# A recommender tower's cross layer: pair products packed into fewer rows, and split on every tile

## The edit

The 780 pairs are laid out anew: six tiles of 126 or 117 rows, made by other shifts, and a seventh tile of 30 leftover pairs. The seventh tile of the groups that are split holds these 30 rows three times (90 rows), in three roles: rows 0 to 29 keep the value, rows 30 to 59 and 60 to 89 get high and low parts by a factor of 0 or -1 from a new input `roles`, on the data and on the weights, so that one matmul gives the three products of the split. From group 4 on the six other tiles are split as well, the low part is written over the pairs, and the high part has two buffers. The leftovers have a factor of their own, loaded anew for each group, and SyncE writes ten pieces of x0 to DRAM for each group in place of four. GpSimd's fold works in place in `scaled` instead of in `both`.

```diff
-NS = (F0 + 1) // 2
-SPT = 3
-NK = -(-NS // SPT)
-PAIR_ROWS = [F0 * len(range(k, NS, NK)) for k in range(NK)]
+SHIFTS = [9, 30, 19, 20, 1, 2]
+FACTOR_START = [9, 6, 3, 0]
+TAIL = 9
+ROWS = 3 * F0 + TAIL
+NK = len(SHIFTS) + 1
+REST = NK - 1
+REST_RUNS = [(9, 18, 21), (9, 28, 11), (29, 9, 10)]
+NR = sum(n for *_, n in REST_RUNS)
+ROLES = 3
+FP32_ROWS = [ROWS] * 4 + [ROWS - TAIL] * 2 + [NR]
+PAIR_ROWS = [ROWS] * 4 + [ROWS - TAIL] * 2 + [ROLES * NR]
...
-SPLIT_FROM, SPLIT = 4, [0, 2, 4, 6]
-HIGH_BEFORE, LOW_BEFORE = 0, 1
-W1_SPLIT_IN = 6
+SPLIT_FROM, FULL = 4, [0, 1, 2, 3, 4, 5]
+SPLIT = FULL + [REST]
+HIGH_BEFORE, LOW_BEFORE = (0, 3), (1, 4)
+W1_SPLIT_IN, W1_LOW_IN = 6, GT * (SPLIT_FROM - 1) - 1
...
# SyncE
+            def load_rest_factor(group):
+
+                sp.wait_ge(*multiplied(group - 1, REST))
+                sp.dma_start(rest_factor[:], rest_of(group % 2, 0, slice(0, 512))).then_inc(rest_in, 16)
...
# GpSimd, fold(T)
-                if T > 0:
-                    pool.wait_ge(x2_ready, T)
-                nc.gpsimd.tensor_tensor(both[:], scaled[:, slot, :], added[:, slot, :], ALU.add).then_inc(joined, 1)
+                nc.gpsimd.tensor_tensor(scaled[:, slot, :], scaled[:, slot, :], added[:, slot, :], ALU.add
+                                        ).then_inc(joined, 1)
...
# TensorE, unit0()
+                nc.tensor.matmul(aux[0:NR, 0:n], pick[0], x0, start=True, stop=True).then_inc(shifted_full, 1)
+                nc.tensor.matmul(ybank[REST // 2][0:NR, 0:n], pick[1], x0, start=True, stop=True).then_inc(shifted_full, 1)
...
# TensorE, layer1(group, ks)
+                        pe.wait_ge(split_low, split + 1)
+                        if k == REST:
+                            pe.wait_ge(w1_rest_ready, 1)
+                            last = nc.tensor.matmul(l1bank[:], w1h[0:n, i, :], pairs_low[0:n, p, k, :],
+                                                    start=False, stop=True)
+                            continue
...
# ScalarE, tile(T)
-                    if n == HIGH_BEFORE and T in SPLIT_IN:
-                        high(*SPLIT_IN[T])
+                    if n in HIGH_BEFORE and HIGH_BEFORE.index(n) < len(SPLIT_IN.get(T, [])):
+                        high(*SPLIT_IN[T][HIGH_BEFORE.index(n)])
...
# VectorE, low(group, k)
+                if k == REST:
...
+                    nc.vector.scalar_tensor_tensor(out=pairs_low[0:n, group % 2, k, :], in0=h, scalar=roles[0:n, 0:1],
+                                                   in1=whole, op0=ALU.mult, op1=ALU.add).then_inc(split_low, 1)
+                else:
+                    nc.vector.tensor_tensor(pairs_low[0:n, group % 2, k, :], whole, h, ALU.subtract).then_inc(split_low, 1)
...
# VectorE, tile(T)
-                dve.wait_ge(joined, T + 1)
+                if T > 1:
+
+                    dve.wait_ge(x2_ready, T - 1)
...
-                    if n == LOW_BEFORE and T in SPLIT_IN:
-                        low(*SPLIT_IN[T])
+                    if n in LOW_BEFORE and LOW_BEFORE.index(n) < len(SPLIT_IN.get(T, [])):
+                        low(*SPLIT_IN[T][LOW_BEFORE.index(n)])
```

More of the change, by code:

```diff
@@ L19 @@
 TPC = NG * GT
-NS = (F0 + 1) // 2
-SPT = 3
-NK = -(-NS // SPT)
-PAIR_ROWS = [F0 * len(range(k, NS, NK)) for k in range(NK)]
-FACTOR_START = [-NK * j % F0 for j in range(SPT)]
-PER = SPT * F0 + NK - 1
-PERIODS = -(-PER // F0)
+SHIFTS = [9, 30, 19, 20, 1, 2]
[9 more added lines that the diff above has]
+PAIR_ROWS = [ROWS] * 4 + [ROWS - TAIL] * 2 + [ROLES * NR]
+PERIODS = 4
+PER = PERIODS * F0
+X0T_WRITES = PERIODS + 2 * len(REST_RUNS)
 VPAIRS = [0, 1, 3]
@@ L90 @@
     PPAIRS_IN.update({T0 - 2: (group, [2]), T0 - 1: (group, [4]), T0: (group, [5, 6])})
-SPLIT_IN = {T: (group, k) for T, (group, ks) in LAYER1_IN.items() for k in ks if group >= SPLIT_FROM and k in SPLIT}
+SPLIT_IN = {T: [(group, k) for k in ks if k in SPLIT] for T, (group, ks) in LAYER1_IN.items() if group >= SPLIT_FROM}
 LAST_L1 = {T: group for T, (group, ks) in LAYER1_IN.items() if ks[-1] == NK - 1}
@@ L152, in build @@
         wt1d, denseT, y = beside[64:64 + D, 0:512], beside[64:64 + D, 512:512 + B], beside[96:97, 0:B]
-        factor = sb("factor", [SPT * F0, 2, 512])
-        pairs = sb("pairs", [SPT * F0, 2, NK, 512])
+        factor = sb("factor", [ROWS, 2, 512])
+        rest_factor = sb("rest_factor", [ROLES * NR, 512])
+        with nc.sbuf_tensor("pairs", [ROWS, 2, NK, 512], fp32) as pairs:
+            pass
+        pairs_low = sb("pairs_low", [ROWS, 2, NK, 512], fp32r)
         x0pos = sb("x0pos", [128, 2, GT, FP])
@@ L158, in build @@
         x1l = sb("x1l", [M, 2, 512], fp32r)
-        w1 = sb("w1", [SPT * F0, NK, M])
+        with nc.sbuf_tensor("w1", [ROWS, NK, M], fp32) as w1:
+            pass
+        w1l = sb("w1l", [ROWS, NK, M], fp32r)
         w2h = sb("w2h", [M, F0, M], fp32r)
@@ L182, in build @@
         at_start = h1[:].rearrange("p k b -> p (k b)")
-        shift, shift_factor = at_start[:, 0:PER], at_start[:, PER:PER + SPT * F0]
+        shift, shift_factor = at_start[:, 0:PER], at_start[:, PER:PER + ROWS]
+        pick = [at_start[:, PER + ROWS + NR * side:PER + ROWS + NR * (side + 1)] for side in range(2)]
         unit_rows = h2[:].rearrange("p k b -> p (k b)")[:, 0:UNIT_GATHERS * D].rearrange("p (k d) -> p k d", d=D)
[L185 to L188, removed]
+        split_h = sb("split_h", [ROWS, 2, 512], fp32r)
+        w1h = sb("w1h", [ROWS, len(SPLIT), M], fp32r)
+        roles = sb("roles", [ROLES * NR, 2])
         ident = sb("ident", [128, 128])
@@ L266, in split_index, with split_products @@
             return (group - SPLIT_FROM) * len(SPLIT) + SPLIT.index(k)
+        def split_products(n):
+            return n // len(SPLIT) * len(FULL) + n % len(SPLIT) + 1
         def gram_rows(c):
@@ L293, in spread_unit @@
                     to_pairs(0, first, n)
+                    cols = slice(first * D, (first + n) * D)
+                    sp.dma_start(rest_factor[:, cols], rest_of(0, 0, cols)).then_inc(rest_in, 16)
             def to_pairs(group, first, n):
@@ L299, in to_pairs, with rest_of @@
                 for start in range(0, PER, F0):
[L300 to L303, removed]
+                    sp.dma_start(t["x0t"][p][start:start + F0, cols],
+                                 x0per[0:F0, p, some, :].rearrange("p b d -> p (b d)")).then_inc(x0t_in[p], 16)
+                for side in range(2):
+                    at = PER + side * NR
+                    for run in REST_RUNS:
+                        a, m = run[side], run[2]
+                        sp.dma_start(t["x0t"][p][at:at + m, cols],
+                                     x0per[a:a + m, p, some, :].rearrange("p b d -> p (b d)")).then_inc(x0t_in[p], 16)
+                        at += m
+                sp.wait_ge(x0t_in[p], from_unit1(group, 16 * X0T_WRITES))
                 for j, start in enumerate(FACTOR_START):
-                    sp.dma_start(factor[j * F0:(j + 1) * F0, p, cols], t["x0t"][p][start:start + F0, cols]
+                    m = min(F0, ROWS - j * F0)
+                    sp.dma_start(factor[j * F0:j * F0 + m, p, cols], t["x0t"][p][start:start + m, cols]
                                  ).then_inc(factor_in[p], 16)
-                for k in range(NK):
-                    sp.dma_start(pairs[0:PAIR_ROWS[k], p, k, cols], t["x0t"][p][k:k + PAIR_ROWS[k], cols]
+                for k, start in enumerate(SHIFTS):
+                    sp.dma_start(pairs[0:PAIR_ROWS[k], p, k, cols], t["x0t"][p][start:start + PAIR_ROWS[k], cols]
                                  ).then_inc(shifted_in[p][k], 16)
+                sp.dma_start(pairs[0:ROLES * NR, p, REST, cols], rest_of(p, 1, cols)).then_inc(shifted_in[p][REST], 16)
+            def rest_of(p, side, cols):
+                at = PER + side * NR
+                return t["x0t"][p][at:at + NR, cols].unsqueeze(0).broadcast_to([ROLES, NR, cols.stop - cols.start])
+            def load_rest_factor(group):
+                sp.wait_ge(*multiplied(group - 1, REST))
+                sp.dma_start(rest_factor[:], rest_of(group % 2, 0, slice(0, 512))).then_inc(rest_in, 16)
             def spread(group):
@@ L356, in _ @@
                 diagonal(group)
+                if group + 1 < NGROUPS:
+                    load_rest_factor(group + 1)
                 if group + 2 < NGROUPS:
@@ L385, in multiply_pairs @@
                 p = group % 2
-                pool.wait_ge(factor_in[p], from_unit1(group, 16 * SPT))
+                pool.wait_ge(factor_in[p], from_unit1(group, 16 * len(FACTOR_START)))
                 for k in ks:
@@ L389, in multiply_pairs @@
                     pool.wait_ge(shifted_in[p][k], from_unit1(group, 16))
-                    nc.gpsimd.tensor_tensor(pairs[0:n, p, k, :], pairs[0:n, p, k, :], factor[0:n, p, :],
-                                            ALU.mult).then_inc(ppairs_ready, 1)
+                    if k == REST:
+                        pool.wait_ge(rest_in, 16 * (group + 1))
```

(113 more changed lines are left out.)

52 lines of the change are left out of this document (30 added, 22 removed).

## The computation

```python
B, F0, D = 512, 39, 16;  CROSS = [128, 128, 128]
e = stack([tbl_f[ids[:, f]] for f in range(39)], axis=1)        # 512 x 39 x 16
x0 = xk = e
for W in (f0, f1, f2):                                          # layers 1, 2, 3
    z = einsum('bfd,bgd->bfgd', x0, xk).reshape(b, f * g, d)
    xk = einsum('bpd,pm->bmd', z, W);  outs.append(xk)
z = sum(concatenate(outs, axis=1), axis=-1)                     # 512 x 384
h = relu(concatenate([z, dense_ctx], axis=1) @ W_top1 + b_top1)
y = relu(h @ W_top2 + b_top2) @ W_top3
```

## The kernel as it stood

| | before |
|---|---|
| time, median of 3 runs (range) | 657.74 us (657.15 to 658.97) |
| the profiled execution: its time, its span | 657.96 us, 656.2 us |
| TensorE matmuls busy | 636.5 us (97%) |
| VectorE busy | 552.8 us (84%) |
| ScalarE busy | 507.4 us (77%) |
| GpSimd busy | 455.5 us (69%) |
| chain that ended last, by engine | TensorE 81%, VectorE 9%, GpSimd 4%, issue 3%, ScalarE 2%, DMA 1% |

### Its profile

One profiled execution on the slowest core, in us unless ns is written; L12 is line 12 of the kernel. 1 busy time (PEld: TensorE's weight loads), 2 busy tenths in 40 slices (PEclk: granted clock), 3 DMA queues, 4 the chain that ended last, 5 costly groups with the idle time before them and its releaser, 6 DMA issues.

```text
span 656.2 us, 11214 instructions
## 1 busy us (share of the span) xinstructions
PE 636.5 (97%) x2940; PEld 501.2 (76%) x2940; DVE 552.8 (84%) x1384; ACT 507.4 (77%) x1723; POOL 455.5 (69%) x416
## 2 busy tenths in 40 slices
PE   3989999999999999999999999999999999999998
PEld 1666757777778878788777888878777888888887
DVE  3798879799998988898899888979799898987880
ACT  1666758788888788788888878878887887878971
POOL 7775886979887786876878687777779774552320
PEclk9999999999999999999999999999999999999999
DMA  4654358231405050240504214050321405000000
GB/s 117 147 130 105 90 149 238 46 103 29 120 14 135 4 140 8 40 110 12 138 3 91 57 33 116 8 141 3 71 78 24 124 9 137 2 4 2 2 0 1
DMA packets 64909, 45.65 MB, mean 70 GB/s; under 512 B 36437, under 2 KB 47647, under 8 KB 64846
## 3 DMA queue, kind: packets, MB, share of 16 engines
q1 hardware_dynamic: 54335, 40.25, 23.1%
q0 software_dynamic: 5120, 1.32, 2.6%
q10 hardware_dynamic: 5391, 3.37, 1.8%
HBM read 38.47 MB, written 5.22 MB: 67 GB/s over the span
## 4 chain that ended last, share of the span: by engine, by line
PE 81%; DVE 9%; POOL 4%; issue 3%; ACT 2%; DMA 1%; DVEq 0%; POOLq 0%; ACTq 0%
PE ybank L555 18%; PE ybank L557 18%; PE ybank L556 18%; PE l1bank L514 7%; PE aux L603 5%; PE gbank L531 5%; DVE scaled L1040 4%; DVE added L1046 2%; PE l1bank L507 2%; PE l1bank L505 2%; PE l1bank L506 2%; ACT prod L790 1%; PE gbank L448 1%; POOL pairs L390 1%; POOL rows L379 1%
## 5 line engine op out<-in xcount | busy, mean ns | idle before, releaser
L790 ACT ACTIVATE prod<-ybank,x0pos 128x128 f32<-128x128 f32 x1536 | 416.9, 387 | 56.6 <-DVE added L1046 33.5
L555 PE MATMUL ybank<-w2h,x1h 128*128 128x512 f32 (+1 forms) x640 | 263.5, 412 | 3.9 <-DVE x1l L958 2.3
L557 PE MATMUL ybank<-w2h,x1l 128*128 128x512 f32 (+1 forms) x640 | 247.0, 386 | 0.0
L556 PE MATMUL ybank<-w2l,x1h 128*128 128x512 f32 (+1 forms) x640 | 246.7, 385 | 0.0
L1040 DVE SCALAR_TENSOR_TENSOR scaled<-ybank,x0pos,scaled 128x128 f32<-128x128 f32 x704 | 198.6, 341 | 49.5 <-PE ybank L557 49.3
L379 POOL DMA_INDIRECT rows<-in_table,ids x150 | 172.9, 1153 | 38.0 <-issue 33.4
L398 POOL TENSOR_TENSOR both<-scaled,added 128x512 f32<-128x512 f32 x63 | 81.7, 1297 | 124.3 <-DVE added L1046 124.2
L1046 DVE TENSOR_TENSOR added<-prod,added 128x512 f32<-128x512 f32 x192 | 155.5, 810 | 3.8 <-ACT prod L790 1.6
L555 PEld LDWEIGHTS ybank<-w2h,x1h 128*128 128x128 f32 x640 | 120.2, 188 | 37.2 <-DVE scaled L1040 8.1
L556 PEld LDWEIGHTS ybank<-w2l,x1h 128*128 128x128 f32 x640 | 120.3, 188 | 25.1
L557 PEld LDWEIGHTS ybank<-w2h,x1l 128*128 128x128 f32 x640 | 120.1, 188 | 23.4
(11 more groups left out here) (102 smaller groups left out, 389.2 us busy)
## 6 DMA issues: line engine op xcount, KB each, us to landing
pairs<-x0t SPq DMA_DIRECT2D x90, 234.0 KB
x0t<-x0per SPq DMA_DIRECT2D x45, 78.0 KB
factor<-x0t SPq DMA_DIRECT2D x45, 78.0 KB
gram<-in_f ACTq DMA_DIRECT2D x3, 832.0 KB, 6.1
rows<-in_table,ids POOLq DMA_INDIRECT x150
pairs<-x0t SPq DMA_DIRECT2D x15, 156.0 KB
x0diag<-x0pos SPq DMA_DIRECT2D x120, 10.0 KB
bounce<-rows SPq DMA_DIRECT2D x15, 80.0 KB, 1.6
```

What stands on the lines that cost most here:

```text
L555: nc.tensor.matmul(out, x1h[:, p, pos], high, start=True, stop=False)
L556: nc.tensor.matmul(out, x1h[:, p, pos], low, start=False, stop=False)
L557: nc.tensor.matmul(out, x1l[:, p, pos], high, start=False, stop=True).then_inc(y_ready, 1)
L790: done = nc.scalar.activation(prod[:, n % PRODS, j * M:(j + 1) * M], ybank[q % RING][:, j * M:(j + 1) * M], ACT.Copy, scale=x0pos[:, p, i, ...
```

## Expected

TensorE was taken to set the steady pace, with VectorE close behind. From 657.7 us, 11.4 us of TensorE work came off, 3.3 us of waits and 0.5 us at the start were added: 650.1 us, range 643.5 to 658 us.

## Timing with the edit

Run time went up by 13.3%.

The changed kernel takes 745.98 us (median of 4 runs, 740.91 to 750.23); the kernel before, beside it, 658.26 us (657.15 to 658.97). The ratio is 1.133, with a 95% interval of 1.126 to 1.141: it is slower by about 88 us. The profiled execution took 740.91 us, with a span of 739.2 us, 83.0 us more than the span before.

The account below looks back on a forecast made before the run.

Parts of the forecast that it names:

- the price of VectorE's shortage: Third tile of a group: VectorE gives out first, TensorE waits for banks, costing a quarter to a third of the gain, 3.3 us.
- The other new transfers are issued well ahead of use: New loads and copies beyond those at the start: claimed to be issued early enough, with no time added to the sum.
- TensorE's 0.95 us less per group: Steady part from group 4: six split products and one leftover matmul cut TensorE from 5.38 to 4.43 us per group.
- the forecast gain of 11.4 us: TensorE's saving of 0.95 us in each of twelve groups, taken to lie on the chain.
- The size of VectorE's new work: Each split group: three more subtractions of 745 ns on VectorE, 2.2 us.
- the 4.5 us of idle time: VectorE's idle time per group, from 12.9 us behind TensorE and 5.3 behind ScalarE in four groups; about 1.4 us left.
- The two more products of the first unit: Start of the kernel: two more matmuls on the chain, 0.43 us a product, put at 0.5 us with small copies.
- The slower case named ahead: VectorE and ScalarE become the limit; subtractions outlast idle time by over 1.2 us per group, about 661 us; slower: chance 0.12.

## Afterwards

### Why the prediction was wrong

Forecast were 650 us, within 643.5 to 658 us; measured were 745.98 us, against 658.26 us before.

**Main cause: where the second low part stands, not how much work it is.** The forecast took TensorE's work and VectorE's room as sums over a group, and put the price of VectorE's shortage at a quarter to a third of the gain, 3.3 us. That step failed: the wait that set the time was TensorE's for a single late operation, and no term of the sum held it. In a tile with two split products, VectorE subtracts the second low part before its step 4, behind a sum that needs ScalarE's fourth product, which stands behind the second cast; TensorE is at layer 1 after its ninth bank and comes there first. It waited 45.0 us in all, made no banks in that time, and VectorE then waited 69.7 us for banks in place of 53.0 us. With nothing changed but the place of the second cast (before ScalarE's second product) and of the second low part (before step 2), the kernel took 683.76 us: 62.2 us of the 87.7 us came back with the same operations, and TensorE's wait for low parts fell to 0.6 us. Some 18 us of the 62.2 are TensorE's clock, as an estimate: its mean was 0.965 in the change and 0.988 in this run. One step later than in the change, with the small load below out of the way, it took 789.89 us, against 735.38 us for the change's own place with that load out of the way; there the cast stayed where it was. In the kernel before a tile had one low part at most, before step 1, and no wait of TensorE for a low part is in its trace.

**"The other new transfers are issued well ahead of use": failed.** The small table of the roles, 126 rows of two numbers and an input of the change, was issued behind the loads for group 3 and landed at 117.1 us; VectorE needed it at 97.2 us and stood 19.93 us. Loading it at the head of the queue brought 10.6 us (735.38 us), and 7.3 us where the low part had already been moved (683.76 to 676.50 us); not the whole stall, because the loads of the next groups were late as well: VectorE then waited 5.5 us for pairs of group 4, and GpSimd 6.0 us for the leftovers' factor of group 3. SyncE issues six more writes to DRAM per group, 2.2 us in its queue, and some transfers more. Group 1 came 6.4 us later than before (3.5 to 6.4 us over the six traces with the new layout), and with both moves made (the table loaded first, the second cast and low part earlier) the way from group 1 to 4 still took 115.1 us against 104.7 us. That these 6.2 and 10.4 us (group 1 then came at 73.8 us) are the extra transfers is only argued from the waits in the trace; no run took them out.

**TensorE's 0.95 us less per group: the work did shrink, but the steady part didn't get faster.** A split product still took three matmuls of 0.23 to 0.24 us where it didn't wait, and the leftovers are one matmul. Yet with both moves made, groups 4 to 15 were 38.9 us apart against 38.7 us before, VectorE was busy 37.95 of 40 us, and it waited 0.9 us for TensorE in 160 us against 12.9 us before. Splitting only half of the tiles, which gives TensorE work back and takes three low parts from VectorE and three casts from ScalarE, made it 38.4 us and 670.31 us in all. So even in the better order the work off TensorE ate the whole of the forecast gain of 11.4 us, not a third of it; that VectorE is where it was lost, and not ScalarE, is read from the traces, in which ScalarE waited for VectorE's sums 83.5 us with both moves and 33.5 us before.

**The size of VectorE's new work: mis-sized.** It was taken as 3 x 745 ns = 2.2 us per group, at the mean of the kernel before. With both moves a low part took 986 ns on average and that of the leftovers 738 ns, so a group has 6 x 0.986 + 0.738 = 6.7 us in place of 4 x 0.745 = 3.0 us, 3.7 us more. VectorE's busy time as a whole grew less, as its sums got shorter: from 141.1 to 151.2 us of the 160 us from 200 us on, some 2.6 us per group, not far over the forecast. What the forecast had wrong beside it is the room: of the 4.5 us of idle time that it counted per group, the part in front of the scalings of ScalarE's products, 5.3 us in 160 us, didn't shrink; it was 7.3 us with both moves. (Of the 5.3 us that it put behind ScalarE, 0.7 were behind TensorE.)

**The two more products of the first unit: right in size.** 0.5 us were forecast, 0.56 us measured; but the start as a whole cost 6.4 us in the same trace, for which the loads are the likely cause, as said.

**The slower case named ahead, about 661 us:** it had the right engine, VectorE, but by amount of work. What came was a loop of waits made by the order, and 746 us; with the order mended and the small load early it was 676.50 us, most of what was left lying ahead of group 4.

### What to carry to other kernels

Work that engine A needs from engine B has a place in B's program, not only a length: ask which step of B stands just before it, what that step itself waits for, and how many buffers A has left when it arrives. A sum of busy times per group can't show this, and idle time of B is no room if A's wait is what makes B idle. When an operation of the sort already in the kernel comes twice in a tile, try the second where the first one is, early; and a small table that is needed once goes to the head of the queue.

### What the runs showed of the hardware

An instruction of VectorE with both inputs in SBUF can take more than twice its time when GpSimd works beside it. From the timeline of after, VectorE (DVE) and GpSimd (POOL):

```profile
310.88 0.68 DVE L1071 TENSOR_TENSOR pairs_low<-pairs,split_h 126x512 fp32r<-126x512 f32 x1
...
314.37 1.71 POOL L441 TENSOR_TENSOR pairs<-pairs,rest_factor 126x512 f32<-126x512 f32 x1
...
314.88 1.75 DVE L1071 TENSOR_TENSOR pairs_low<-pairs,split_h 117x512 fp32r<-117x512 f32 x1
```

The slow one starts 0.51 us into GpSimd's product and ends 0.55 us after that product ends (316.08 us), which is near the length of a free one, 0.68 us, though it has nine rows fewer: it looks blocked until GpSimd is done. Seven of the 72 low parts of pair tiles began in this product of GpSimd, and each took 1.75 us; the 17 that had no arithmetic of GpSimd beside them took 0.68 to 0.69 us. The Trainium skill, "SBUF — State Buffer", section "SBUF: two separate sides", says that such an instruction of VectorE and one of GpSimd that reads SBUF take a shared port pair one after the other, each for its whole length; these two instructions agree with that. No run here took GpSimd's work away to show it.

TensorE's clock, 1.00 everywhere before, fell in or behind waits: 0.71 in the four us behind a wait of 2.00 us that ended at 316.68 us, and 0.79 in the 40 us that hold TensorE's wait of 14.38 us behind the late table. Not every wait did it: there were 36 for low parts, and nine of the thirteen windows of 40 us from 180 to 700 us were under 1.00. Where the clock fell, a wait cost more than its own length: behind the 14.38 us the matmuls came 0.43 us apart in place of 0.23 until 123.3 us. The mean clock went with the waits for low parts from run to run, the table loaded early in all three: 0.99 with 0.6 us of them (second cast and low part moved ahead), 0.963 with 45.2 us (the change's own places), 0.935 with 76.4 us (low part one step later).
